# Row-tiled plain scores in three attention layers, paired normalisation, and a fused mask-and-maximum pass

## What was changed

The operands of the scores are laid on row tiles. In layers two and four the two halves of a unit use two different groups of 32 partitions, in layer three two different groups of 64, so that a product contracts over 32 or 64 partitions, and the spread copies have 2 or 4 members instead of 8. Layer four's scores are one plain float32 product instead of two of rounded parts, and the low parts of its queries and keys are no longer made. A call of `scores` now makes both halves, after waiting for both halves of the unit before. In layers two and four the sums lie beside the values in PSUM and are inverted for two units at once. In layer two the mask and the maximum are one `tensor_tensor_reduce` per head, which writes the negated score plus mask and its minimum; the exponential takes the scale -1.

```diff
+ROW_TILE = 32
+QUAD3 = ROW_TILE // DH3
 SCALE3 = float(DH3) ** -0.5
 EPS0, EPS1, EPS2, EPS3 = 1e-5, 1e-6, 1e-5, 1e-6
 MASKED = -2.0 ** 127
+ABOVE_ALL = 2.0 ** 127 * 1.5
+FUSED = (1,)
...
+def scaled_before(n):
+
+    return 2 * sum(layer not in FUSED for layer, _, _ in UNITS[:n - N0])
...
-        q_m = carve("q_m", [B, FC, HT, TOK])
+        q_m = carve("q_m", [B, FC, 2, TOK])
+        carve("unused", [B * FC * (HT - 2) * TOK])
         gelu_t = carve("gelu_t", [B, IC, TOK])
-        k_m2 = carve("k_m2", [B, FC, HT, TOK])
-        q_st = carve("q_st", [B, GR3, TOK], F32R)
+        k_m2 = carve("k_m2", [B, FC, 4, TOK])
+        q_st = carve("q_st", [B, GR3 // 2, TOK])
+        k_m3 = carve("k_m3", [B, QUAD3, TOK])
         m2_w = carve("m2_w", [2 * FC * INNER])
-        k_hi_m = carve("k_hi_m", [B, KV3 * TOK], F32R)
-        k_lo_m = carve("k_lo_m", [B, KV3 * TOK], F32R)
...
+        def norm_of(layer, u):
+
+            return (u, 1) if layer == 2 else (u // 2, 2)
...
-            def scores(layer, b, u, halves=(0, 1)):
+            def scores(layer, b, u):
+
                 n = number(layer, b, u)
-                for half in halves:
-                    if n > N0:
-
-                        pe.wait_ge(scaled_halves, 2 * (n - 1 - N0) + half + 1)
-                    (scores1, scores2, scores3)[layer - 1](b, u, half).then_inc(scores_halves, 1)
+                if n > N0:
+
+                    if UNITS[n - N0 - 1][0] in FUSED:
+                        pe.wait_ge(max_halves, 2 * (n - N0))
+                    else:
+                        pe.wait_ge(scaled_halves, scaled_before(n))
+                for mm in (scores1, scores2, scores3)[layer - 1](b, u):
+                    mm.then_inc(scores_halves, 1)
...
-                pe.wait_ge(o_copied, n)
+                if layer == 2 or u % 2 == 0:
+                    pe.wait_ge(o_copied, n)
...
+            def quadrant(g):
+                return slice(g * ROW_TILE, (g + 1) * ROW_TILE)
+
+            def scores1(b, u):
                 t, part = divmod(u, 2)
                 pe.wait_ge(q_m_ready[b][t], 1)
                 copied(f"k1_{b}")
-                for j in range(2):
-                    mm = pe.matmul(ps_s[:, 0, half, j * KEYS1:(j + 1) * KEYS1],
-                                   q_m[:, b, t, part * 4 + half * 2 + j, :], ks[:, b, t, :], start=True, stop=True)
-                return mm
+                last = [None, None]
+                for e in range(2):
+                    for half in range(2):
+                        own = quadrant(part * 2 + half)
+                        last[half] = pe.matmul(ps_s[:, 0, half, e * KEYS1:(e + 1) * KEYS1], q_m[own, b, t, e, :],
+                                               ks[own, b, t, :], start=True, stop=True)
+                return last
...
-            def scores2(b, t, half):
+            def scores2(b, t):
                 copied(f"q2_{b}")
                 pe.wait_ge(k_m2_ready[b], t + 1)
-                return pe.matmul(ps_s[:, 0, half, :], qs[:, b, t, :],
-                                 k_m2[:, b, t, half * 4:half * 4 + 4, :].rearrange("p h i -> p (h i)"),
-                                 start=True, stop=True)
+                return [pe.matmul(ps_s[:, 0, half, :], qs[HALF[half], b, t, :],
+                                  k_m2[HALF[half], b, t].rearrange("p h i -> p (h i)"), start=True, stop=True)
+                        for half in range(2)]
...
-            def scores3(b, g, half):
+            def scores3(b, g):
                 copied(f"q3_{b}")
                 pe.wait_ge(k3_m_ready[b], 1)
-                for k, part in enumerate((k_hi_m, k_lo_m)):
-                    mm = pe.matmul(ps_s[:, 0, half, :], q_st[:, b, g, :], part[:, b, half * 512:(half + 1) * 512],
-                                   start=k == 0, stop=k == 1)
-                return mm
+                pair, e = divmod(g, 2)
+                last = [None, None]
+                for half in range(2):
+                    own = quadrant(e * 2 + half)
+                    last[half] = pe.matmul(ps_s[:, 0, half, :], q_st[own, b, pair, :],
+                                           k_m3[own, b].rearrange("p h s -> p (h s)"), start=True, stop=True)
+                return last
...
+            def masked_max(layer, b, u, halves=(0, 1)):
+
+                n, heads = number(layer, b, u), 2 if layer == 1 else 4
+                for half in halves:
+                    dve.wait_ge(scores_halves, 2 * (n - N0) + half + 1)
+                    to = split_heads(layer, probs[:, n % 4, half * 512:(half + 1) * 512])
+                    score = split_heads(layer, ps_s[:, 0, half, :])
+                    for j in range(heads):
+                        at = half * heads + j
+                        ins = nc.vector.tensor_tensor_reduce(to[:, j], score[:, j], mask_of(layer, b)[:, 0], -1.0, ABOVE_ALL,
+                                                             ALU.add, ALU.min, negmax[:, n % 4, at:at + 1])
+                    ins.then_inc(max_halves, 1)
...
-                own, src, _ = rows_of(layer, u)
+                _, units = norm_of(layer, u)
                 dve.wait_ge(o_ready, number(layer, b, u) + 1)
-                nc.vector.reciprocal(sums_inv[own], src).then_inc(sums_inverted, 1)
+                nc.vector.reciprocal(sums_inv[:], ps_sums).then_inc(sums_inverted, units)
 
             def copy_o(layer, b, u):
 
-                own, _, t = rows_of(layer, u)
+                t, units = norm_of(layer, u)
                 dve.wait_ge(sums_inverted, number(layer, b, u) + 1 - N0)
-                nc.vector.tensor_tensor(att[own, b, t * TOK:(t + 1) * TOK], ps_o[own], sums_inv[own],
-                                        ALU.mult).then_inc(o_copied, 1)
+                at = slice(t * TOK, (t + 1) * TOK)
+                if layer == 2:
+                    nc.vector.tensor_tensor(att[:, b, at], ps_o, sums_inv[:], ALU.mult).then_inc(o_copied, 1)
+                else:
+                    for own, other in (HALF, HALF[::-1]):
+                        nc.vector.tensor_tensor(att[own, b, at], ps_o[own], sums_inv[other], ALU.mult).then_inc(o_copied, 1)
...
-            scaled(1, 0, 3, (0,))
+            masked_max(1, 0, 3, (0,))
             copy_o(1, 0, 1)
-            row_max(1, 0, 3, (0,))
-            scaled(1, 0, 3, (1,))
-            row_max(1, 0, 3, (1,))
-            scaled(1, 1, 0, (0,))
-            row_max(1, 1, 0, (0,))
-            scaled(1, 1, 0, (1,))
-            invert_sums(1, 0, 2)
-            row_max(1, 1, 0, (1,))
-            copy_o(1, 0, 2)
...
                 src = ready(f"q3_{b}")
-                for g in range(GR3):
-                    own = HALF[g % 2]
-                    ins = nc.scalar.activation(q_st[own, b, g, :], src[own, g // 2 * TOK:(g // 2 + 1) * TOK], ACT.Identity,
-                                               bias=col_of("bq", g)[own], scale=1.0)
-                ins.then_inc(q3_hi_ready[b], 1)
+                for pair in range(GR3 // 2):
+                    ins = nc.scalar.activation(q_st[:, b, pair, :], src[:, pair * TOK:(pair + 1) * TOK], ACT.Identity,
+                                               bias=col_of("bq", pair), scale=1.0)
+                copied(f"q3_{b}", ins)
...
-            def spread(dst, src):
+            def spread(dst, src, mask, n):
 
                 return nc.gpsimd.tensor_tensor(
-                    dst, src[:, None, :].broadcast_to([P, HT, TOK]),
-                    col[:, COLS["head_mask"]:COLS["head_mask"] + HT].unsqueeze(2).broadcast_to([P, HT, TOK]), ALU.mult)
+                    dst, src[:, None, :].broadcast_to([P, n, TOK]),
+                    col[:, COLS[mask]:COLS[mask] + n].unsqueeze(2).broadcast_to([P, n, TOK]), ALU.mult)
 
             def spread_q1(b):
                 pool.wait_ge(qs_ready[b], 1)
-                spread(q_m[:, b, 1], qs[:, b, 1, :]).then_inc(q_m_ready[b][1], 1)
+                spread(q_m[:, b, 1], qs[:, b, 1, :], "head_mask", 2).then_inc(q_m_ready[b][1], 1)
 
             def spread_k2(b, t):
                 copied("k2")
-                spread(k_m2[:, b, t], ks2[:, t, b * TOK:(b + 1) * TOK]).then_inc(k_m2_ready[b], 1)
+                spread(k_m2[:, b, t], ks2[:, t, b * TOK:(b + 1) * TOK], "half_mask", 4).then_inc(k_m2_ready[b], 1)
 
             def spread_k3(b):
                 copied("k3")
-                kv_mask = col[:, COLS["kv_mask"]:COLS["kv_mask"] + KV3].unsqueeze(2).broadcast_to([P, KV3, TOK])
-                for dst, src in ((k_hi_m, k3_hi[:].bitcast(F32)), (k_lo_m, k3_lo[:])):
-                    ins = nc.gpsimd.tensor_tensor(dst[:, b, :].rearrange("p (h s) -> p h s", h=KV3),
-                                                  src[:, None, b * TOK:(b + 1) * TOK].broadcast_to([P, KV3, TOK]), kv_mask,
-                                                  ALU.mult)
-                ins.then_inc(k3_m_ready[b], 1)
+                spread(k_m3[:, b], ks3[:, b * TOK:(b + 1) * TOK], "kv_mask", QUAD3).then_inc(k3_m_ready[b], 1)
```

(92 more changed lines are left out.)

14 lines of the change are left out of this document (1 added, 13 removed).

## What the kernel has to compute

```python
x = layer0(x, ctx)        # 16 heads of 64, softmax, output product, layer norm
x = layer1(ctx, x)        # 16 heads of 16, 256 keys (128 of ctx, masked, and 128 of x), then an MLP of 1024
x = layer2(x, ctx)        # 16 heads of 16, 128 keys, boolean mask, then an MLP of 1024
x = layer3(x, ctx)        # 32 query heads of 8 on 8 key heads, 128 keys, additive mask, layer norm
# in each of them
scores = einsum(q, k) * scale
attn = softmax(where(mask, scores, lowest))
out = einsum(attn, v)
```

## Baseline

| | value |
|---|---|
| time, median of 3 runs | 255.45 us (255.4 to 256.11) |
| time of the profiled execution | 256.72 us |
| span of its slowest core | 254.9 us (cores 252.5 to 254.9) |
| granted TensorE clock, by core | 0.972 to 0.989 |
| TensorE busy in the span | 232.1 us (91%) |
| VectorE busy | 160.2 us (63%) |
| ScalarE busy | 148.4 us (58%) |
| GpSimd busy | 84.2 us (33%) |
| one maximum over 128x512 (L1091) | 673 ns, 40 of them |
| one unit's scores in layer three (L700, on the chain) | 1.72 us |
| a low part of the queries in layer four (L925) | 0.35 us, eight of them |
| one exponential, 128x128 / 128x256 (L1535) | 390 / 502 ns |

### One profiled run, no edit

The page is one execution under the profiler, slowest core; times in us unless marked ns, Lnnn a source line. Parts: engine busy times, 40 slices in busy tenths (PEclk is TensorE's granted clock), DMA queues, the critical chain, the costliest instruction groups (busy, mean ns, idle before and its releaser), DMA issues.

```text
span 254.9 us, 5358 instructions; the slowest of 8 cores (252.5 to 254.9 us)
## 1 busy us (share of the span) xinstructions
PE 232.1 (91%) x2122; PEld 188.8 (74%) x2122; DVE 160.2 (63%) x308; ACT 148.4 (58%) x412; POOL 84.2 (33%) x76
## 2 busy tenths in 40 slices
PE   7599999999999999899999999999989999787661
PEld 2498888878888788797878788787749788655550
DVE  2238566455666453357998961837793449999943
ACT  3248476576766645326755686036659159989910
POOL 6044274744637414420300228676020301000101
PEclk9679999999999999999999999999999999999995
DMA  5999519406200000000993000000000000000000
GB/s 129 286 360 324 156 17 254 129 16 171 90 0 3 0 4 0 3 0 0 269 278 118 1 3 3 0 0 3 0 1 3 0 3 0 4 0 3 0 23 21
DMA packets 4696, 17.02 MB, mean 67 GB/s; under 512 B 704, under 2 KB 2496, under 8 KB 4032
## 3 DMA queue, kind: packets, MB, share of 16 engines
q1 hardware_dynamic: 4672, 16.68, 22.0%
HBM read 16.42 MB, written 0.26 MB: 65 GB/s over the span
## 4 chain that ended last, share of the span: by engine, by line
PE 75%; DVE 15%; ACT 4%; DMA 3%; issue 2%; SPq 0%; POOLq 0%; ACTq 0%; POOL 0%; DVEq 0%
PE ps_w L416 11%; PE ps_t L477 6%; PE ps_w L428 6%; PE ps_s L607 6%; PE ps_s L445 6%; PE ps_t L467 6%; PE ps_t L568 4%; DVE probs L1083 4%; PE ps_w L660 4%; DVE negmax L1091 3%; PE ps_w L669 3%; PE ps_s L622 3%; PE ps_s L669 3%; DMA z_raw<-ctx_dram 3%; PE ps_w L499 3%; DVE sums_inv L1098 2%
## 5 line engine op out<-in xcount | busy, mean ns | idle before, releaser
L1535 ACT ACTIVATE probs<-probs,negmax 128x128 f32<-128x128 f32 (+1 forms) x128 | 44.0, 418 | 15.4 <-DVE negmax L1091 15.1
L1702 POOL TENSOR_TENSOR probs<-probs,rsum 128x1024 f32<-128x1024 f32 (+1 forms) x16 | 29.4, 1840 | 40.2 <-DVE rsum L954 39.5
L1484 ACT ACTIVATE probs<-ps_s,negmax 128x256 f32<-128x256 f32 x64 | 29.6, 480 | 2.1 <-DVE negmax L959 1.8
L1542 ACT COPY pt<-ps_t 128x512 f32<-128x512 f32 x40 | 21.6, 582 | 13.9 <-PE ps_t L568 13.6
L1098 DVE RECIPROCAL sums_inv<-ps_s 64x128 f32<-64x128 f32 (+1 forms) x20 | 19.1, 956 | 15.3 <-PE ps_s L624 7.5
L1091 DVE TENSOR_REDUCE negmax<-probs 128x4 f32<-128x512 f32 (+1 forms) x40 | 26.6, 673 | 0.6
L416 PE MATMUL ps_w<-z_hi,w_hi 128*128 128x256 f32 x64 | 20.6, 322 | 3.4 <-DVE z_lo L980 3.0
L568 PE MATMUL ps_t<-ident,probs 128*128 128x128 f32 x160 | 21.9, 277 | 0.6 <-ACT probs L1535 0.6
L568 PEld LDWEIGHTS ps_t<-ident,probs 128*128 128x128 f32 x160 | 17.9, 141 | 4.8 <-issue 2.4
L1083 DVE SCALAR_TENSOR_TENSOR probs<-ps_s,mask_t 128x512 f32<-128x512 f32 x24 | 16.4, 683 | 6.6 <-PE ps_s L700 3.8
L1692 POOL TENSOR_TENSOR w_lo<-w_raw,w_hi 128x1024 fp32r<-128x1024 f32 x7 | 16.6, 2371 | 11.5 <-ACT w_hi L1463 11.5
(11 more groups left out here) (165 smaller groups left out, 531.6 us busy)
## 6 DMA issues: line engine op xcount, KB each, us to landing
w_raw<-w_dram SPq DMA_DIRECT2D x7, 768.0 KB, 6.6
m_w<-wm_dram SPq DMA_DIRECT2D x2, 2048.0 KB, 13.6
a_w<-wa_dram SPq DMA_DIRECT2D x2, 1024.0 KB, 10.6
row<-rows_dram SPq DMA_DIRECT2D x1, 1376.0 KB, 12.6
w_raw<-w_dram SPq DMA_DIRECT2D x3, 256.0 KB, 7.7
a_w<-wa_dram SPq DMA_DIRECT2D x1, 704.0 KB, 8.5
wo<-wo_t_dram SPq DMA_DIRECT2D x1, 512.0 KB, 13.0
z_raw<-x_dram SPq DMA_DIRECT2D x1, 256.0 KB, 2.8
```

Of the source, the lines that this page charges most:

```text
L1484: ins = nc.scalar.activation(probs[:, slot, j * LEN:(j + 1) * LEN], ps_s[:, n % 2, h, it * LEN:(it + 1) * LEN], ACT.Exp, bias=negmax[:, sl ...
L1535: ins = nc.scalar.activation(part, part, ACT.Exp, bias=negmax[:, n % 4, j:j + 1], scale=1.0)
L1702: nc.gpsimd.tensor_tensor(pv, pv, rsum[:, n % 4, first:4].unsqueeze(2).broadcast_to(list(pv.shape)), ALU.mult).then_inc(probs_ready, 1)
```

## Measured

The kernel now needs 2.2% more time.

| | before | after |
|---|---|---|
| median time (four executions each) | 255.78 us (255.4 to 257.39) | 262.04 us (three of the four: 261.25, 261.94, 262.14) |
| ratio | | 1.0224, 95% interval 1.0187 to 1.0262 |
| profiled execution / its slowest span | 256.72 / 254.9 us | 261.25 / 259.5 us |
| cores of that execution | 252.5 to 254.9 us | 254.4 to 259.5 us |
| TensorE busy, slowest core | 232.1 us | 230.7 us |

The changed kernel is 2.2% slower, although VectorE has 21 us less to do.

What follows compares the result with a forecast made beforehand. TensorE was taken to bind layer two, VectorE and ScalarE to be full in layer four. Gains of 5.5 + 2.5 + 2.7 - 0.3 = 10.4 us led to 245.0 us, range 240.5 to 250.0.

Steps and rivals of the forecast that it cites:

- The forecast gain, 10.4 us: Whole kernel: 5.5 us from layer two, 2.5 from layer three, 2.7 from layer four, less 0.3 at the tail.
- Row tiles overlap: Scores of layers two and three: a unit falls from about 1.9 to 0.95 us and from 1.72 to 0.86 us.
- The pair of rows from which I argued: Layer one: twelve scores on alternating 64-row halves take 0.91 us, twelve full-row products of the same width 1.63 us.
- The fused pass costs 0.45 us a head: Layer two, VectorE: two passes, 0.9 us, replace 1.36 us per half, 7 us over sixteen halves.
- Layer two gains TensorE's 7 us less 1.5 us for the wait on both halves: Layer two: eight shorter units save TensorE some 7 us; later scores cost about 1.5 us, so 5.5 us arrive.
- Layer three gains 2.5 us: Layer three: TensorE saves 3.4 us, about 2.5 us arrive because part of its scores lie behind VectorE.
- Layer four gains 2.7 us, up to ScalarE's idle time: Layer four: VectorE gives up 4.3 us, but ScalarE idles only 0.71 us in ten, so 2.7 us arrive.
- a loss of 0.3 us: Tail of the kernel: the pair's second multiplication costs 0.3 us.
- The strongest way to be slower: Layer four's scores double, 0.87 us more for eight units, the rest gains nothing: 259 us; slower given 0.05.

## Afterwards

### Why the prediction was wrong

I had forecast 245.0 us (240.5 to 250.0); it took 262.0 us. The main cause of the slowdown is TensorE's clock, which falls after gaps that the change brought in: the slowest core lost 5.1 us to it in layer two, while a core with the same program that kept its clock ended at 254.4 us, level with the slowest before (254.9 us). The gaps come from the new hand-over, which gives VectorE a unit's scores whole: with the scores handed over half by half, layer two had a low stretch on none of eight cores instead of five, and the median core took 253.0 instead of 256.9 us. The forecast gain, 10.4 us, did not come even where the clock was kept: that core was 1.4 us slower from layer two on. So of the 17 us by which I was wrong, about 12 are gains that never came and 5 are clock.

- **Row tiles overlap** (right). I took a unit of layer two to fall from 1.92 us to half of that, 0.95 us; two tiles took 1.11 us. The pair of rows from which I argued, 0.91 against 1.63 us in layer one, would have given 1.07. A unit took 1.11 instead of 1.72 us in layer three, where I had said 0.86, and 1.11 instead of 0.93 us in layer four, where I had said about 0.9. The Trainium skill, "TensorE: Matmul & The Clock Gate", Part 3, states for four 32-row tiles a speedup of 3.07; two tiles here gave 1.92 / 1.11 = 1.73, and what four give no run here shows.
- **The fused pass costs 0.45 us a head** (right, though no row of before stood behind the figure). It measured 0.42 us, with 0.08 us beside it to read its result, and a half of two heads 0.77 us on the chain of waits (0.43 and 0.34) against a forecast of 0.9 us; VectorE's busy time fell from 160.2 to 139.0 us.
- **Layer two gains TensorE's 7 us less 1.5 us for the wait on both halves** (the step that failed). With the clock kept, the layer went from 58.0 to 58.5 us. TensorE's busy time fell by 4.8 us, not 7, and its idle time grew by 5.3 us, not 1.5. Before, TensorE refilled half a score buffer while VectorE took the maxima of the other; now the buffer is free only after both, so TensorE stands idle 1.3 to 1.9 us three times and VectorE waits 11.0 us where it had waited 2.4. I had priced one later start, not a loop of two engines that take turns in each of eight units. Handing over halves gave back only 1.9 us at equal clock: the idle time went to 0.9 us, but halves made apart don't overlap, and TensorE was busy 3.0 us longer. So neither arrangement had both the 7 us and the old hand-over.
- **The clock was in no term of the sum** (the other thing that failed). TensorE had been busy all through layer two's attention at 1.00 on all eight cores. With the gaps, five of eight cores ran stretches at 0.50 and lost 1.7 to 5.1 us, and each of their six falls began in a gap or at most 1.1 us after one. With unread products in two of the three gaps there was no fall after these two (two of eight cores before) and five of eight cores fell after the third; but with a third row group at work on unread products and no gap filled, none fell after the first two either, so the filling itself is not proven there. The time is that of the slowest core, so a fall on any of eight counts.
- **Layer three gains 2.5 us** (wrong). TensorE had 2.0 us less to do, yet the layer went from 38.7 to 38.5 us. The shorter scores ended in a wait of 1.15 us for ScalarE's gelu and, later in the layer, in waits for VectorE.
- **Layer four gains 2.7 us, up to ScalarE's idle time** (wrong). Its scores took 26.2 us from first to last instead of 24.8. VectorE's lighter load met later scores: it waited 10.6 us for them, where it had waited 1.4. The likely reason is that a unit's first half comes 1.1 us after the buffer is free, not 0.47 us; no run changed that alone. That the second unit's scores had moved behind the whole outer product is not the reason: with them moved back, and handed over half by half, it was 26.0 us. The end of the kernel gained 0.3 us on core 0, where I had put a loss of 0.3 us.
- **The strongest way to be slower** (tiles that don't overlap and a fused pass of 0.7 us, 259 us) is not what happened: the tiles overlapped, and the time was lost elsewhere. Its own terms give 255.4 and eight times 0.87, or 262.4 us; that this is near what was measured is chance.

What stays open: why some cores fall after a gap and others, with the same program and gap, do not; and how far thin products count beside gaps. The length of a gap does not settle it. In layer four of the kernel before, with products on all rows, TensorE idled more (4.26, 3.88, 3.68 and 4.28 of 5 us busy from 215 to 235 us on core 1, the longest gap 1.32 us) and no core fell; half by half, with 32-row products, three of eight fell at 4.75 and 4.22 busy and a longest gap of 0.78 us; with twins of these products on the idle rows none did. That speaks for the rows, yet filler in the gaps, with the thin products left as they were, also left no core low there. Each count is from one profiled execution, and the twins and the filler ran on another chip than their base.

### What to carry to other kernels

Saving time on an engine that shares one buffer with another is worth something only if the buffer's turn gets shorter: add up release, refill and hand-over as a loop before subtracting the saved work. If the saving needs both halves of the buffer at once, as overlapping row tiles did here, it costs the fine hand-over, and the two have to be priced against each other. Where TensorE has been busy without a gap, count a new gap like these (1.3 to 1.9 us) twice, once as idle time and once as a possible stretch at half clock, and on eight cores price it at the unluckiest core. Look at the span and clock core by core first: here core 0 was 1.4 us slower by its schedule alone, and the rest of the 6 us was clock.

### What the runs showed of the hardware

- Eight cores with the same instructions and the same gaps of 1.3 to 1.9 us do not all lose their clock: three of eight kept 1.00 through layer two, and in layer two the others lost 1.7, 3.4, 3.4, 3.5 and 5.1 us.
- Unread products of 32 rows on the idle row groups ran beside the real ones at no measurable cost (26.1 against 26.0 us for layer four's scores).
- Seven unread products in gaps of the second half of layer four, 0.43 us each, went with a ratio of 1.0004 instead of 1.0141 (on another chip).
- Two plain float32 products of 32 rows and 512 columns on different row groups took 1.11 us together; one alone took 1.05 us.
